# Attention scores as sixteen 32-row products in four row tiles, in place of four products with block-diagonal keys

**Profiler page.** The page is one execution under the profiler, slowest core; times in us unless marked ns, Lnnn a source line. Parts: engine busy times, 40 slices in busy tenths (PEclk is TensorE's granted clock), DMA queues, the critical chain, the costliest instruction groups (busy, mean ns, idle before and its releaser), DMA issues.

```text
span 437.4 us, 7028 instructions
## 1 busy us (share of the span) xinstructions
PE 423.8 (97%) x1882; PEld 292.6 (67%) x1882; DVE 217.2 (50%) x946; ACT 241.0 (55%) x770; POOL 114.3 (26%) x126
## 2 busy tenths in 40 slices
PE   5799999999999999999999999999999999999995
PEld 2345555555555555567888888888888888888884
DVE  5698898989898989968700060000520001400004
ACT  1588888888888888844333343333433333433332
POOL 5566656666666666202000000000000000000002
PEclk9699999999999999999999999999999999999999
DMA  6673010101010101404400020000020000200002
GB/s 195 208 200 82 1 48 0 48 0 48 0 48 0 48 0 50 144 1 145 144 1 0 1 96 0 1 0 1 3 93 0 0 0 0 96 1 0 1 0 96
DMA packets 11553, 19.72 MB, mean 45 GB/s; under 512 B 1808, under 2 KB 3984, under 8 KB 11408
## 3 DMA queue, kind: packets, MB, share of 16 engines
q1 hardware_dynamic: 10816, 19.41, 13.8%
q10 hardware_dynamic: 720, 0.10, 0.1%
HBM read 15.31 MB, written 4.19 MB: 45 GB/s over the span
## 4 chain that ended last, share of the span: by engine, by line
PE 54%; DVE 1%; issue 0%
PE bank L911 27%; PE bank L171 27%; PE bank L146 1%; DVE x_all L861 0%; DVE ffn L856 0%
## 5 line engine op out<-in xcount | busy, mean ns | idle before, releaser
L821 ACT ACTIVATE hidden<-bank,bias 128x512 f16<-128x512 f32 x64 | 44.0, 687 | 143.9 <-PE bank L171 139.7
L446 ACT ACTIVATE probs<-probs,minus_max 128x128 f32<-128x128 f32 x256 | 98.9, 389 | 13.8 <-DVE minus_max L531 13.7
L171 PE MATMUL bank<-x_t,w_hi 128*128 128x512 f32 x256 | 100.7, 393 | 0.3 <-PEq L212 0.3
L911 PE MATMUL bank<-w_hi,hidden 128*128 128x512 f32 x256 | 100.5, 393 | 0.0
L171 PE MATMUL bank<-x_t,w_lo 128*128 128x512 f32 x256 | 100.4, 392 | 0.0
L911 PE MATMUL bank<-w_lo,hidden 128*128 128x512 f32 x256 | 99.8, 390 | 0.0
L155 DVE CAST x_t<-bank 128x1024 fp32r<-128x1024 f16 x4 | 4.9, 1223 | 130.5 <-PE bank L171 130.5
L667 PE MATMUL bank<-k_diag,q_t 128*128 128x512 f32 x128 | 65.9, 641 | 2.3 <-DVE k_diag L560 2.3
L813 POOL TENSOR_TENSOR x_all<-ffn_gated,x_all 128x512 f32<-128x512 f32 x2 | 3.0, 1518 | 225.9 <-ACT ffn_gated L841 225.9
L531 DVE CUSTOM_DVE_ANT_0 probs<-bank,causal 128x128 f32<-128x128 f32 x256 | 57.9, 286 | 4.4 <-issue 3.6
L710 PE MATMUL bank<-w_out,mixed_t 128*128 128x512 f32 x128 | 57.5, 592 | 0.0
(11 more groups left out here) (73 smaller groups left out, 442.1 us busy)
## 6 DMA issues: line engine op xcount, KB each, us to landing
w_raw<-in_w_t SPq DMA_DIRECT2D x16, 512.0 KB, 3.7
x_all<-in_x SPq DMA_DIRECT2D x16, 256.0 KB, 2.6
out<-x_all SPq DMA_DIRECT2D x16, 256.0 KB, 2.1
ctx_all<-in_ctx SPq DMA_DIRECT2D x16, 64.0 KB, 2.6
w_out<-in_w_out_t SPq DMA_DIRECT2D x1, 1024.0 KB, 8.6
norm_w<-in_q_norm_w SPq DMA_DIRECT2D x1, 256.0 KB, 3.3
bias<-in_bias SPq DMA_DIRECT2D x1, 256.0 KB, 4.9
norm_w<-in_k_norm_w ACTq DMA_DIRECT2D x1, 64.0 KB, 4.6
```

What stands on the lines that cost most here:

```text
L171: last = nc.tensor.matmul(ps_hidden[f % 2][:, :], half[:, k * F + f * P:k * F + (f + 1) * P], x_t[:, k, :], start=(k == 0 and half is w0_h ...
L446: nc.scalar.activation(row, row, ACT.Exp, bias=minus_max[:, c.u, h:h + 1], scale=-1.0, accum_out=prob_sum[:, c.u, h:h + 1]).then_inc(exped, 1)
L821: nc.scalar.activation(hidden16[:, f % 2, :], ps_hidden[f % 2][:, :], ACT.Gelu, bias=bias0[:, f:f + 1]).then_inc(hidden_rounded, 1)
L911: last = nc.tensor.matmul(ps_out[t][:, :], hidden[f % 3][:, t * P:(t + 1) * P], half[:, f * D:(f + 1) * D], start=(f == 0 and half is w1_h ...
```

**Starting point.**

- median of 3 runs: 438.3 us
- the profiled execution, its span: 437.4 us
- mean granted TensorE clock over the span: 0.991 of full speed
- TensorE busy in the span: 423.8 us (97%)
- attention stage, steady part 45 to 151 us: TensorE, VectorE, ScalarE, GpSimd busy: 106.0, 97.5, 91.3, 65.0 of 106.0 us
- feed-forward stage, 185 to 437 us: TensorE, VectorE, ScalarE busy: 247.1, 54.5, 93.8 of 252.0 us

**Reference program.**

```python
x = x + tanh(g_xattn) * attention(layernorm(x), ctx, ctx)
x = x + tanh(g_ffn) * ffn(layernorm(x))            # 512 -> 2048 -> 512, gelu, float16 roundings

# attention
q, k = rope(rms_norm(q) * q_norm_w), rope(rms_norm(k) * k_norm_w)
qg = q.reshape(B, 4, 4, T, 32)                      # group, head in the group
scores = einsum('bgnqd,bgkd->bgnqk', qg, k) / sqrt(32)
attn = softmax(where(causal, scores, -1e30))
out = einsum('bgnqk,bgkd->bgnqd', attn, v) @ w_out.T
```

**Change tried.** Keys are kept as one transposed 128x128 tile, `k_t`. The scores of group g and head n are one product over the 32 partitions of g, and go to bank g, columns n*128 on (before: bank n, columns g*128 on). The sixteen products run in one sequence ahead of the transposes of the previous probabilities, and signal once. The transposed probabilities use two banks in turn where they used four, and their order in `probs` is by group.

```diff
+def place(n, g):
+    return g, n * P
...
-        k_diag = sb("k_diag", [P, 2, GROUPS * P])
+        k_t = sb("k_t", [P, 2, P])
...
+        warm = sb("warm", [P, D])
...
-        probs_t_banks = banks[4:6] + ps_scores[2:]
+        probs_t_banks = banks[4:6] * 2
...
-            nc.gpsimd.memset(k_diag[:, :, :], 0.0).then_inc(k_zeroed, 1)
+            nc.gpsimd.memset(warm[:, :], 0.0).then_inc(k_zeroed, 1)
...
 # ScalarE, exponentials (VectorE's mask_and_max likewise, reading ps_scores[bank][:, col:col + P])
-                    row = probs[:, c.u, h * P:(h + 1) * P]
+                    bank, col = place(h // GROUPS, h % GROUPS)
+                    row = probs[:, c.u, bank * D + col:bank * D + col + P]
...
 # ScalarE, step (VectorE's copy_keys likewise, in the first steps)
-                        for g in range(GROUPS):
-                            rows = slice(g * HD, (g + 1) * HD)
-                            nc.scalar.activation(k_diag[rows, c.u, g * P:(g + 1) * P], ps_scores[0][rows, 0:P],
-                                                 ACT.Copy).then_inc(k_copied, 1)
+                        nc.scalar.activation(k_t[:, c.u, :], ps_scores[0][:, 0:P], ACT.Copy).then_inc(k_copied, 1)
...
 # VectorE, mask_and_max
-                    dve.wait_ge(scored, PER_GROUP * c.b + n + 1)
+                    dve.wait_ge(scored, c.b + 1)
...
 # TensorE
-            def scores(c, heads):
-                if 0 in heads:
-                    pe.wait_ge(q_copied, c.b + 1)
-                    pe.wait_ge(k_copied, GROUPS * (c.b + 1))
-                for n in heads:
-                    nc.tensor.matmul(ps_scores[n][:, :], q_t[:, c.u, n * P:(n + 1) * P], k_diag[:, c.u, :],
-                                     start=True, stop=True).then_inc(scored, 1)
+            def scores(c):
+                pe.wait_ge(q_copied, c.b + 1)
+                pe.wait_ge(k_copied, c.b + 1)
+                for n in range(PER_GROUP):
+                    for g in range(GROUPS):
+                        rows = slice(g * HD, (g + 1) * HD)
+                        last = nc.tensor.matmul(ps_scores[g][:, n * P:(n + 1) * P], q_t[rows, c.u, n * P:(n + 1) * P],
+                                                k_t[rows, c.u, :], start=True, stop=True)
+                last.then_inc(scored, 1)
 
             def transpose_probs(c):
                 for n in range(PER_GROUP):
-                    pe.wait_ge(exped, HEADS * c.b + GROUPS * (n + 1))
-                    if n < 2:
-                        after(pe, probs_copied[n], 2 * c.b)
+                    if n == 0:
+                        pe.wait_ge(exped, HEADS * c.b + HEADS)
+                    after(pe, probs_copied[n % 2], 2 * c.b + n // 2)
...
 # apply_values
-                    last = nc.tensor.matmul(ps_mixed[rows, :], v_tile[:, c.u, rows], by_group[:, g, :, :],
+                    last = nc.tensor.matmul(ps_mixed[rows, :], v_tile[:, c.u, rows], probs_t[:, g, :],
                                             start=True, stop=True)
...
 # step
                 if front:
                     transpose_qk(front)
+                if front:
+                    scores(front)
                 if back:
                     transpose_probs(back)
-                if front:
-                    scores(front, (0, 1))
-                else:
+                if not front:
                     transpose_x(pe, 0)
                 if back:
                     transpose_inv_sum(back)
                     apply_values(back, front)
-                if front:
-                    scores(front, (2, 3))
-                else:
+                if not front:
                     pe.wait_ge(x_copied, 2)
                     first_product(pe, 0, 0)
                 if back:
                     project(back)
```

More of the change, by code:

```diff
@@ L530, in mask_and_max @@
                         h = n * GROUPS + g
+                        bank, col = place(n, g)
                         nc.vector.tensor_tensor_reduce(
-                            out=probs[:, c.u, h * P:(h + 1) * P], in0=ps_scores[n][:, g * P:(g + 1) * P],
+                            out=probs[:, c.u, bank * D + col:bank * D + col + P], in0=ps_scores[bank][:, col:col + P],
                             in1=causal[:, :], scale=-1.0, scalar=3.0e38, op0=ALU.add, op1=ALU.min,
@@ L557, in copy_keys @@
                 dve.wait_ge(qk_transposed, 2 * c.b + 2)
[L558 to L561, removed]
+                nc.vector.tensor_copy(k_t[:, c.u, :], ps_scores[0][:, 0:P]).then_inc(k_copied, 1)
             def step(s):
@@ L658, in transpose_qk @@
                     .then_inc(qk_transposed, 1)
-            def scores(c, heads):
-                if 0 in heads:
-                    pe.wait_ge(q_copied, c.b + 1)
-                    pe.wait_ge(k_copied, GROUPS * (c.b + 1))
-                for n in heads:
-                    nc.tensor.matmul(ps_scores[n][:, :], q_t[:, c.u, n * P:(n + 1) * P], k_diag[:, c.u, :],
-                                     start=True, stop=True).then_inc(scored, 1)
+            def scores(c):
[7 more added lines that the diff above has]
+                last.then_inc(scored, 1)
             def transpose_probs(c):
                 for n in range(PER_GROUP):
-                    pe.wait_ge(exped, HEADS * c.b + GROUPS * (n + 1))
-                    if n < 2:
-                        after(pe, probs_copied[n], 2 * c.b)
-                    for g in range(GROUPS):
-                        h = n * GROUPS + g
-                        last = nc.tensor.transpose(probs_t_banks[n][:, g * P:(g + 1) * P],
+                    if n == 0:
+                        pe.wait_ge(exped, HEADS * c.b + HEADS)
+                    after(pe, probs_copied[n % 2], 2 * c.b + n // 2)
+                    for q in range(GROUPS):
+                        h = n * GROUPS + q
+                        last = nc.tensor.transpose(probs_t_banks[n][:, q * P:(q + 1) * P],
                                                    probs[:, c.u, h * P:(h + 1) * P], ident[:, :])
@@ L698, in apply_values @@
                     pe.wait_ge(q_copied, front.b + 1)
-                by_group = probs_t[:, :, :].rearrange("p n (g q) -> p g n q", g=GROUPS)
                 for g in range(GROUPS):
                     rows = slice(g * HD, (g + 1) * HD)
-                    last = nc.tensor.matmul(ps_mixed[rows, :], v_tile[:, c.u, rows], by_group[:, g, :, :],
+                    last = nc.tensor.matmul(ps_mixed[rows, :], v_tile[:, c.u, rows], probs_t[:, g, :],
                                             start=True, stop=True)
@@ L739, in _ @@
             for _ in range(WARM_UP):
-                nc.tensor.matmul(ps_proj[:, :], k_diag[:, 0, 0:P], k_diag[:, 1, :], start=True, stop=True)
+                nc.tensor.matmul(ps_proj[:, :], warm[:, 0:P], warm[:, :], start=True, stop=True)
             pe.wait_ge(const_made, 5)
```

**Predicted.** It took the loop through GpSimd, TensorE, ScalarE and VectorE as the bound: 1.85 + 2.0 + 3.2 = 7.05 us against 3.87, on average 2.8 us more a step, 42 us over fifteen steps, hence 479 us; range 462 to 506.

**Effect.** New time over old: 1.0974, so slower.

The changed kernel took 482.49 us (median of four runs, 479.2 to 483.65) against 438.94 us before (median of four, 438.25 to 440.09): a ratio of 1.0974, 95% interval 1.0932 to 1.1015, or 43.6 us more. The profiled execution's span is 480.2 us; mean granted TensorE clock 0.957 of full speed, 0.991 before.

What follows compares the result with a forecast made beforehand.

Steps and rivals of the forecast that it cites:

- Scores could start 1.85 us after the rotation: Attention step, rotation's end to first scores: one key copy of about 0.3 us replaces four pieces taking 1.13 us.
- Transposes and copies behind the scores put 3.2 us on the loop: Between scores and first mask: transposes 0.96 and 0.48, two copies of 0.69, handovers about 0.4 us.
- The sixteen products take 2.0 us, between 1.07 and 3.8: New scores on TensorE, 32 instructions: 1.07 us if row tiles overlap, 3.8 at the transposes' pitch, 2.0 taken.
- The stretch from rotation to mask: Part of the attention loop from GpSimd's rotation end to VectorE's first mask: 3.87 us before, 7.05 us forecast.
- The loop through GpSimd sets the step: Attention step: GpSimd rotates, TensorE transposes, ScalarE copies, TensorE scores, VectorE masks and normalises, and GpSimd waits for that.
- both kinds of step come to one length: Attention steps with rotations ending 10.53 and 11.31 us apart before: both forecast at about 13.7 us.
- The sum: Rotation to first mask: 1.85 + 2.0 + 3.2 = 7.05 us against 3.87, leading to 479 us.
- forecast 2.8: Average growth of an attention step: 3.2 and 2.4 us in the two kinds, 42 us over fifteen steps.
- The change removes little from the stretch: Rotation to first mask: the saving named is the key copy, 1.13 us down to about 0.3.
- The rival, 426 us: Transposes and copies stay hidden in VectorE's slack; shorter key copy saves 0.8 us in each of fifteen steps; faster 0.06.
- the forecast's upper bound: Scores on TensorE: 32 instructions at the transposes' pitch of 0.12 us would take 3.8 us, giving about 507 us.

**Why the prediction was right: the order of TensorE's queue, and two errors that cancelled.**

The main cause of the 43.6 us is the place of the probability transposes and scores in TensorE's queue. With the transposes put back ahead of the scores, and nothing else, the kernel took 456.7 us in place of 482.5, which is 25.8 of the 43.6 us. Before, TensorE had no idle time in a step of 10.92 us, because it transposed probabilities while queries and keys were copied and made the second half of the scores while VectorE prepared the input of the projection. The change pulls both fillers out. The products shrink from 3.65 to 1.11 us of the queue, but 3.55 us of waits appear (0.84 + 0.25 + 0.40 + 2.06), the other rows hold the queue 0.75 us longer, and a step at full clock takes 12.68 us.

The waits cost in two ways. With the longest of them, ahead of the output projection, filled by two products whose result nobody reads, the clock stayed up and the kernel took 469.7 us; with both remedies it took 457.4 us, as with the order alone. So some 13 us of the loss go away with either remedy, 12 more only with the order, and 18 with neither.

Point by point:

- *Scores could start 1.85 us after the rotation.* Right: 1.74 us, from the end of the rotation at 118.26 to 120.00; the key copy fell from 1.13 to 0.27.
- *Transposes and copies behind the scores put 3.2 us on the loop.* Right: 121.11 to 124.30 is 3.19 us, and VectorE's two copies in it are 0.69 each, as summed.
- *The sixteen products take 2.0 us, between 1.07 and 3.8.* Mis-sized: they hold the queue for 1.11 us, almost the lower bound. The stretch from rotation to mask became 6.04 us and not 7.05, and the step 12.68 us at full clock and not 13.7.
- *The loop through GpSimd sets the step, and both kinds of step come to one length.* Right at full clock, though the one length was put down without a row: with the wait filled, rotations end 12.60 and 12.77 us apart in the two kinds. It is not the whole path where the clock was down: there the rotation ended 1.6 to 2.0 us before TensorE was through with its long projection (130.84 and 132.83), and TensorE's own queue set the step.
- *What the sum left out: the granted clock.* The sum took the projection at its length of before. In nine of fourteen steps the clock was down in the projection behind its wait, and it took 5.11 to 5.40 us in place of 3.70. With the wait filled by useless products the time fell to 469.7 us, so the clock is 12.8 us of the loss in this order. The sum, 479 us, was 9.3 us too high for the kernel at full clock and left out these 12.8: that is why it came within 1% of 482.5. It was right by its mechanism, and as close as this by luck: the mean step grew by 13.68 - 10.92 = 2.76 us, forecast 2.8.
- *The change removes little from the stretch.* Said too narrowly. It was read from the loop through GpSimd and VectorE; TensorE's rows show that TensorE itself was full, and there the change removed 2.54 us a step. In the new order alone, with the old block-diagonal products, the kernel took 535.0 us.
- *The rival, 426 us, if the transposes hid in VectorE's slack.* It did not come: VectorE waits 0.61 and 0.75 us for the transposed banks and masks only then.

The granted clock was 1.00 from 92 to 100 us and 0.57 from 100 to 104 us, in a projection that follows a wait of 2.07 us. The Trainium skill, "TensorE: Matmul & The Clock Gate", in "HAM oscillation — how this bites in real kernels", describes the same pattern: waits between bursts of products bring the clock down, so that each next burst starts at half speed. The trace agrees in kind and not in size: the waits of that section's example are 3 to 5 us long, here 2.07 us came before the fall, and five of fourteen projections behind such a wait did not slow down.

What stays open: the kernel with the order put back is still 17.5 us above the one before. The useless products showed that the clock is little of the rest: added to that kernel they left it at 457.4 us, with every projection at full speed and one step of fourteen slowed by the clock elsewhere, by about 1.5 us. Which part of the change the other 16 to 17 us come from stays open. The trace points to the two transpose banks in turn (VectorE waits 0.75 us for the last transposes and 0.45 us before the first mask, in every other step, where it had no idle time before); that is argued from the rows and not shown. Neither four banks with row tiles nor half of the scores put back into the wait ahead of the projection was run.

**What to carry to other kernels.**

An engine that is never idle in a step may owe that to its order: before moving work in its queue, list the waits that the work now fills, and price each wait that would open. Fewer busy microseconds on the full engine bring nothing if its queue then stands still for longer. When the estimate opens a wait on TensorE, ask what the granted clock will be behind it. And price two remedies together, not as a sum: the order and the filled wait took off 25.8 and 12.8 us alone, and together no more than the first.

**What the runs showed of the hardware.**

- Row tiles overlap in float32: 32 instructions on 32 partitions and 128 columns with 32 weight loads took 1.17 us, against 3.70 us for the eight full ones of 512 columns with the same result (in the new order with block-diagonal keys), a factor of 3.2 where four tiles could give 4. The Trainium skill, "TensorE: Matmul & The Clock Gate", "Measured speedup vs the span model", gives 3.07 for four row tiles of 512 columns; the trace here agrees, with 128 columns each. The pitch of full transposes with their loads, 0.12 us an instruction, which was the forecast's upper bound, did not show: 1.11 / 32 is 0.035 us.
- The fall of the clock is not decided by the length of the wait just before: projections at 3.70 us and at 5.38 us both follow a wait of 2.06 to 2.07 us. With the wait filled, all of them ran at full speed.
- Useless work can pay: two products of no use in each step took 12.8 us off the changed kernel (482.5 to 469.7), and nothing once the order was put back (456.7 and 457.4).
